# A selective-scan stage with its step inputs in PSUM, halved sums on GpSimd, and two VectorE operations given to ScalarE

### Which function is being tuned?

```python
proj = hidden_states @ W_in + b_in                    # 512 -> 2048
hidden, gate = jnp.split(proj, 2, axis=-1)
conv_out = silu(causal_depthwise_conv(hidden, conv_w, conv_b))
xproj = conv_out @ W_x
dt_in, Bm, Cm = jnp.split(xproj, [128, 144], axis=-1)
delta = softplus(dt_in @ W_dt + b_dt)
A = -jnp.exp(a_log)
def step(h, inp):                                     # 112 steps, 1024 channels, 16 states
    dt_t, B_t, C_t, x_t = inp
    dA = jnp.exp(dt_t[..., None] * A)
    h = dA * h + (dt_t * x_t)[..., None] * B_t[:, None, :]
    y = jnp.einsum('bdn,bn->bd', h, C_t)
    return (h, y)
y = (scan(step) + conv_out * d_param) * silu(gate)
x = x + y @ W_out + b_out
```

### What was edited?

The step inputs dtx (dt times the convolved input) no longer have a tile in SBUF: they are made group by group in the unused ends of the two PSUM buffers of u. GpSimd, after its product by C, adds the upper two states to the lower two in 12 of the 16 units, and TensorE has two matmuls in those units where it had four. ScalarE writes conv * d_param into the bank before a group's matmuls, which all accumulate upon it, and copies the step projection z out of PSUM with its bias. The output bias is added to x by GpSimd at the start; the sums go to a DRAM tensor through a buffer in bc[1] and are read back per batch in place of x. Two lags grow by one, and z, exp and the softplus steps stand elsewhere in the slots.

```diff
@@ -23,17 +23,17 @@
 Q_EPS = 1e-5
-LAGS = (2, 3, 4, 4, 5, 8)
+LAGS = (2, 3, 4, 4, 6, 9)
 SLOTS = dict(
     hid=(0, 0), mix=(3, 4), gate=(6, 7), xp=9, dtp=11, out=(13, 14), last_out=(0, 7),
-    z=12, parts=14, lost=15, res=15, last_res=11, sp=1, dtx=2,
-    kh=2, raw=5, silu=8, kx=10, el=13, ln=15,
-    halved=(),
+    z=12, parts=14, lost=15, res=15, last_res=11, sp=1,
+    kh=2, raw=5, silu=8, kx=10, el=12, ln=15,
+    halved=(0, 1, 2, 3, 4, 5, 6, 7, 8, 11, 13, 15),
     wq=(0, 1, 2, 3))
...
@@ -827,7 +826,6 @@
             z = sb("z", [P, CT, L])
             e = hid[:, :, TAPS - 1:TAPS - 1 + L]
             dt = [sb(f"dt{p}", [P, CT, L]) for p in range(2)]
-            dtx = sb("dtx", [P, CT, L])
             bc = [sb(f"bc{p}", [P, 2, N, L]) for p in range(2)]
             dtin = sb("dtin", [P, L])
             bcT = sb("bcT", [2 * N, L])
...
@@ -838,14 +836,20 @@
             rows = ahead[0:L, 0:B * DM].rearrange("p (b d) -> p b d", b=B)
             vrow = ahead[0:VEC, B * DM:B * DM + DI]
+            bout = y[0][0:L, :, :].rearrange("p c t -> p (c t)")[:, 0:DM]
+            moved = bc[1][0:L, :, :, :].rearrange("p a n t -> p (a n t)")[:, 0:(B - 1) * DM].rearrange("p (b d) -> p b d", b=B - 1)
             pre0, pre1 = bank("pre0"), bank("pre1")
             yb = [bank(f"yb{i}") for i in range(2)]
             u = ctx.enter_context(nc.psum_tensor("u", [P, RU, 1024], F32))
+            dtx = u[:, :, NC * NU * L:(NC * NU + 1) * L]
             v_loaded, alog_loaded, w_hid_loaded, w_gate_loaded, w_x_loaded, w_out_loaded = (
                 sem("v_loaded"), sem("alog_loaded"), sem("w_hid_loaded"), sem("w_gate_loaded"), sem("w_x_loaded"), sem("w_out_loaded"))
             vec_psum, vec_ready, a_exp, a_ready = sem("vec_psum"), sem("vec_ready"), sem("a_exp"), sem("a_ready")
             cleared = sem("cleared")
+            sums_open = sem("sums_open")
+            bout_loaded, moved_ready, moved_stored = sem("bout_loaded"), sem("moved_ready"), sem("moved_stored")
             stats_seen = sem("stats_seen")
             x_in, rest_in, stats_done, mv_done, lnv_done, rstd_ready = (
                 sem("x_in"), sem("rest_in"), sem("stats_done"), sem("mv_done"), sem("lnv_done"), sem("rstd_ready"))
...
@@ -966,11 +970,14 @@
                         if late:
                             sp.wait_ge(x1_ready, last)
                             sp.dma_start(x1_dram[b - 1], x1[:, :]).then_inc(x1_stored, 16)
-                        if this:
+                        if this and not (isinstance(b, int) and b == 0):
                             due(sp, x1_stored, left)
-                            sp.dma_start(x1[:, :], x[b]).then_inc(xr_in, 16)
+                            sp.dma_start(x1[:, :], xb_dram[b]).then_inc(xr_in, 16)
                     spread(0, 0)
+                    sp.wait_ge(moved_ready, B)
+                    sp.dma_start(xb_dram[1:B].rearrange("b t d -> t b d"), moved).then_inc(moved_stored, 16)
+                    sp.wait_ge(moved_stored, 16)
                     run(sp, period)
                     sp.wait_ge(bc_stored, 16 * B)
...
@@ -982,13 +989,21 @@
                                             base=0, pattern=[[-1, P]], channel_multiplier=1).then_inc(ident_ready, 1)
                     pool.wait_ge(ident_ready, 2)
+                    def moved_inputs(b):
+                        dst = x1[:, :] if b == 0 else moved[:, b - 1, :]
+                        nc.gpsimd.tensor_tensor(dst, rows[:, b, :], bout, ALU.add).then_inc(moved_ready, 1)
                     def after_shared(b, k):
                         if isinstance(b, int) and b == B - 1:
                             return
-                        for slot, done in (("parts", sum_done), ("lost", lost_ready), ("sp", dt_ready), ("dtx", dtx_ready)):
+                        for slot, done in (("parts", sum_done), ("lost", lost_ready), ("sp", dt_ready)):
                             if k == (at[slot] - C_LAG - 1) % UNITS:
                                 pool.wait_ge(done, b + 2)
+                        if (k + C_LAG + 1 - INPUT_LAG) % UPC == 0:
+                            ahead = k + C_LAG + 1 - INPUT_LAG
+                            pool.wait_ge(dtx_ready, GROUPS * b + ahead // UPC + 1)
                     def outputs(b, p, k):
...
@@ -998,7 +1013,7 @@
                         i = nc.gpsimd.tensor_tensor(states, states, of_states(bc[p], 1, k), ALU.mult)
                         if k in HALVED:
                             i.then_inc(prod_done, 1)
-                            pool.wait_ge(prod_done, len(HALVED) * b + HALVED.index(k) + 1)
+                            pool.wait_ge(prod_done, len(HALVED) * b + sum(not taken(b, i) for i in HALVED if i < k) + 1)
                             i = nc.gpsimd.tensor_tensor(states[:, :, 0:NU // 2, :], states[:, :, 0:NU // 2, :],
                                                         states[:, :, NU // 2:NU, :], ALU.add)
                         i.then_inc(hc_ready, 1)
...
@@ -1009,6 +1024,12 @@
                             if unit and not taken(unit[0], unit[2]):
                                 outputs(*unit)
+                    pool.wait_ge(bout_loaded, 16)
+                    pool.wait_ge(x_in, 16)
+                    moved_inputs(0)
+                    pool.wait_ge(rest_in, 16)
+                    for b in range(1, B):
+                        moved_inputs(b)
                     run(pool, period)
                 @block.scalar
...
@@ -1064,13 +1085,24 @@
                         due(act, bc_stored, 16 * b)
                         nc.scalar.copy(bcT[:, :], pre1[0:2 * N, P:P + L]).then_inc(xp_ready, 1)
+                    def keep_z(b):
+                        act.wait_ge(conv_ready, b + 1)
+                        for half in range(2):
+                            act.wait_ge(z_psum, 2 * b + half + 1)
+                            for c in range(4):
+                                ct = 4 * half + c
+                                i = nc.scalar.activation(z[:, ct, :], (pre0, pre1)[half][:, c * L:(c + 1) * L],
+                                                         ACT.Identity, bias=vec[:, ct, BDT:BDT + 1])
+                            i.then_inc(z_ready, 1)
                     def exp_of(b, p):
                         act.wait_ge(z_ready, 2 * b + 2)
                         nc.scalar.activation(e, z[:, :, :], ACT.Abs).then_inc(abs_done, 1)
                         act.wait_ge(abs_done, b + 1)
                         nc.scalar.activation(e, e, ACT.Exp, scale=-1.0).then_inc(exp_done, 1)
                         act.wait_ge(exp_done, b + 1)
-                        due(act, dtx_ready, b - 1)
+                        due(act, dtx_ready, GROUPS * (b - 1))
                         due(act, dA_ready, UNITS * (b - 1))
                         nc.scalar.activation(dt[p][:, :, :], e, ACT.Identity, bias=1.0).then_inc(one_done, 1)
...
@@ -1078,6 +1110,15 @@
                         act.wait_ge(one_done, b + 1)
                         act.wait_ge(sum_done, b + 1)
                         nc.scalar.activation(e, dt[p][:, :, :], ACT.Ln).then_inc(ln_done, 1)
+                    def skip_term(b, p, g):
+                        due(act, y_ready, GROUPS * b + g - 1)
+                        for c in range(NC):
+                            ct = NC * g + c
+                            i = nc.scalar.activation(yb[g % 2][:, c * L:(c + 1) * L], conv[p][:, ct, :], ACT.Identity,
+                                                     scale=vec[:, ct, DP:DP + 1])
+                        i.then_inc(skip_ready, 1)
                     def decays(b, p, k):
...
@@ -1094,6 +1135,9 @@
                     def period(b, p, late, this, more):
                         for s in range(UNITS):
+                            unit = unit_at(b, p, s, SUM_LAG, late, this)
+                            if unit and unit[2] % UPC == 0:
+                                skip_term(unit[0], unit[1], unit[2] // UPC)
                             unit = unit_at(b, p, s, DECAY_LAG, late, this)
                             if unit:
                                 decays(*unit)
...
@@ -1198,7 +1246,7 @@
                     def sum_states(b, p, k):
                         g, q = k // UPC, k % UPC
                         if q == 0:
-                            due(pe, y_ready, GROUPS * b + g - 1)
+                            pe.wait_ge(skip_ready, GROUPS * b + g + 1)
                         if taken(b, k):
                             pe.wait_ge(taken_ready, TAKEN.index(k) + 1)
                         else:
...
@@ -1206,19 +1254,18 @@
                         terms = NU // 2 if k in HALVED or taken(b, k) else NU
                         for n in range(terms):
                             i = nc.tensor.matmul(yb[g % 2][:, 0:NC * L].rearrange("p (c t) -> p c t", c=NC), ident[:, :],
-                                                 h[:, k % RH, :, n, :], start=(q == 0 and n == 0),
```

(77 more changed lines are left out.)

### What does the profiler show before the change?

One profiled execution on the slowest core, in us unless ns is written; L12 is line 12 of the kernel. 1 busy time (PEld: TensorE's weight loads), 2 busy tenths in 40 slices (PEclk: granted clock), 3 DMA queues, 4 the chain that ended last, 5 costly groups with the idle time before them and its releaser, 6 DMA issues. The chain is left out here.

```text
span 864.2 us, 14211 instructions
## 1 busy us (share of the span) xinstructions
PE 774.3 (90%) x5104; PEld 660.5 (76%) x5104; DVE 642.3 (74%) x740; ACT 570.4 (66%) x1483; POOL 350.5 (41%) x132
## 2 busy tenths in 40 slices
PE   5879799999999999999998569696999999986996
PEld 5869699799798897997995446594988888864553
DVE  4359999999999999999999997511444434466893
ACT  2569979879879779789598773265433323248783
POOL 0018578587587696695784885000000000000000
PEclk9989899999999999999999899998999999998998
DMA  8510201102002002002003500495101100000100
GB/s 287 175 63 1 97 1 37 72 2 86 22 0 86 21 0 86 21 0 98 9 30 129 188 1 21 106 357 137 32 23 41 46 36 37 1 1 1 32 22 32
DMA packets 17692, 52.64 MB, mean 61 GB/s; under 512 B 2434, under 2 KB 3458, under 8 KB 16116
## 3 DMA queue, kind: packets, MB, share of 16 engines
q1 hardware_dynamic: 17652, 52.11, 17.9%
HBM read 48.32 MB, written 3.78 MB: 60 GB/s over the span
## 5 line engine op out<-in xcount | busy, mean ns | idle before, releaser
L998 POOL TENSOR_TENSOR h<-h,bc 128x896 f32<-128x896 f32 x126 | 349.8, 2778 | 191.7 <-DVE h L1371 126.9
L1090 ACT ACTIVATE dA<-dt,a_neg 128x111 f32<-128x111 f32 x1024 | 292.8, 376 | 44.9 <-DVE h L1371 27.7
L1371 DVE TENSOR_TENSOR_SCAN h<-dA,u 128x896 f32<-128x896 f32 x128 | 257.5, 2012 | 7.2 <-ACT dA L1090 7.0
L1208 PE MATMUL yb<-h,ident 128*128 128x224 f32 x1016 | 217.7, 364 | 34.7 <-POOL h L998 33.9
L1208 PEld LDWEIGHTS yb<-h,ident 128*128 128x128 f32 x1016 | 189.8, 194 | 55.3 <-POOL h L998 36.0
L1362 DVE TENSOR_TENSOR u<-dtx,bc 128x896 f32<-128x896 f32 x128 | 142.5, 1114 | 6.9 <-PE pre L1145 2.5
L1152 PE MATMUL pre<-hT,w_in 128*128 (+1 forms) x1024 | 119.8, 277 | 0.9 <-ACT hT L1027 0.6
L1152 PEld LDWEIGHTS pre<-hT,w_in 128*128 128x128 f32 x1024 | 119.5, 194 | 1.3 <-ACT hT L1027 0.8
L1169 PE MATMUL pre<-hid,diag 128*128 128x112 f32 x512 | 59.3, 275 | 0.0
L1169 PEld LDWEIGHTS pre<-hid,diag 128*128 128x128 f32 x512 | 59.2, 192 | 0.0
L1220 PE MATMUL pre<-w_out,ym 128*112 128x512 f32 x128 | 58.3, 598 | 0.0
(11 more groups left out here) (167 smaller groups left out, 914.9 us busy)
## 6 DMA issues: line engine op xcount, KB each, us to landing
bc<-bc_dram SPq DMA_DIRECT2D x8, 1792.0 KB, 6.5
raw<-in_L_ffn_w_dram SPq DMA_DIRECT2D x2, 4096.0 KB, 30.3
w_in<-in_L_attn_W_in_dram SPq DMA_DIRECT2D x8, 512.0 KB, 8.1
hT<-in_ctx_dram SPq DMA_DIRECT2D x4, 750.0 KB
kv<-in_ctx_dram SPq DMA_DIRECT2D x4, 750.0 KB
w_out<-in_L_attn_W_out_dram SPq DMA_DIRECT2D x1, 2048.0 KB
x<-in_x_dram SPq DMA_DIRECT2D x8, 224.0 KB, 2.5
x_dram<-x SPq DMA_DIRECT2D x8, 224.0 KB, 2.3
```

The lines of the kernel that those rows point to most:

```text
L998: i = nc.gpsimd.tensor_tensor(states, states, of_states(bc[p], 1, k), ALU.mult)
L1090: i = nc.scalar.activation(dA[:, k % RA, (c * NU + n) * L + 1:(c * NU + n + 1) * L], dt[p][:, ct, 1:L], ACT.Exp, scale=a_neg[:, ct, state: ...
L1208: i = nc.tensor.matmul(yb[g % 2][:, 0:NC * L].rearrange("p (c t) -> p c t", c=NC), ident[:, :], h[:, k % RH, :, n, :], start=(q == 0 and n ...
L1371: nc.vector.tensor_tensor_scan(states, dA[:, k % RA, :], u[:, k % RU, 0:NC * NU * L], 0.0, ALU.mult, ALU.add).then_inc(scan_done, 1)
```

### How long did it take before?

| | us |
|---|---|
| median of 3 runs | 864.27 (863.55 to 868.27) |
| profiled execution | 866.07, span 864.2 |
| TensorE busy | 774.3 (90% of the span) |
| VectorE busy | 642.3 (74%) |
| ScalarE busy | 570.4 (66%) |
| GpSimd busy | 350.5 (41%) |
| VectorE busy from 220 to 290 us | 67.4 of 70 |
| ScalarE busy from 150 to 500 us | 60.40 + 60.38 + 57.11 + 56.20 + 58.25 of 350 |
| bias matmuls, 16 records of 634 ns | 8.9 |
| VectorE gating operations, 224 wide | 391 ns each |
| summing matmuls of the scan stage, 1016 records | 217.7 |
| ScalarE, four copies 112 wide with a bias, one after another | 1.05 to 1.09 |

### Did it help?

The edit saved 3.2% of the run time.

The changed kernel takes 839.24 us, the median of 4 runs (832.89 to 841.20), beside 864.62 us before (863.55 to 868.27, 4 runs). The ratio is 0.968, with a 95% interval of 0.963 to 0.972. The profiled execution took 841.20 us with a span of 839.4 us, beside 864.2 before.

What follows compares the result with a forecast made beforehand. VectorE was taken to bound the scan stage, with ScalarE close after the change: 61.0 - 58 = 3 us over about 7.5 periods is 23 us, less 2 at the start, 21 us. Forecast 843 us, 829 to 856.

Steps and rivals of the forecast that it cites:

- VectorE as the pace-setter: Scan stage: VectorE sets the pace, with batches 61.04 us apart and 50 us of each in u products and scans.
- TensorE's lighter load: Scan stage: TensorE sheds 10 of 27 us of summing matmuls and 1.1 us of bias matmul a batch, buying only shorter waits.
- The work taken off VectorE: Per batch: eight skip operations (2.6 us), two z copies of 0.624 us and 1.6 us of waiting go, 5.4 us.
- The forecast need of 56.1 us: Scan stage: the time VectorE would need per batch after the change, about 56.1 us.
- The step product: Scan stage on VectorE: one operation of 1.09 us becomes four of about 0.39, 0.5 us more a batch.
- GpSimd: Scan stage: 16 products of 2.1 us and twelve half-width additions of about 1.1 are 47 us a batch, below VectorE's.
- The strongest rival: Scan stage: u product still holds GpSimd at 3.0 us, batch about 70 us, kernel some 930 us; slower given 0.05.
- ScalarE: Scan stage: busy 51.0 us a batch, it gets sixteen operations of about 0.27, so 55.3, plus waits for dt and TensorE.
- My 58 us for two engines near 56: Scan stage: VectorE and ScalarE, with in-order waits on each other, should settle near 58 us a batch.
- The start: Before the scan stage: some 2 us lost, as normalising waits for GpSimd's additions and ScalarE takes the first z.
- the sum of 21 us: Whole kernel: 23 us gained over the scan stage, less some 2 us at its beginning, 21 us.
- 7.5 batches: Scan stage: the gain of 3 us a batch counted over about 7.5 periods, 23 us.

### Why the prediction's time was right, and which of its steps were not

The forecast was 843 us, 829 to 856, and the kernel took 839.2. The cause of the gain is that the change relieves two engines that both stood near their limit, VectorE and TensorE. A full batch of the scan stage, which is any behind the first, went from 60.6 to 56.5 us. Over seven batches, the first of which gained nothing, that is 24.6 us, and the profiled span fell by 24.8; the end of the stage and what follows it gave 4.7 more, and the start took 4.5.

**VectorE as the pace-setter: half of it.** I wrote that VectorE set the pace and that TensorE's lighter load would buy only shorter waits. This step failed. Before, TensorE was busy 59.8 us of a full batch of 60.6 and VectorE 58.1. With the skip term and z moved to ScalarE and the bias matmul gone, but nothing changed on GpSimd's side, the kernel took 851.1 us: TensorE was busy without a gap, and a full batch took 57.9 us. With all of the change except those moves it took 856.5 us: VectorE was busy 59.0 us of a full batch of 59.9. Only both together give 56.5. The additions on GpSimd are the smaller part of this: with them alone left out, the kernel took 844.1 us at a full batch of 57.9, so they bring 1.4 of the 4.1 us. The bias matmul was out in the run of 851.1 us too, so VectorE's relief by itself was not tried. With the bias matmul in, TensorE's floor was 59.1 us, measured in the kernel before with only the step input moved to PSUM, so that relief could have bought at most 1.5 us a batch.

**The work taken off VectorE: right in direction, too large in size.** I took 5.4 us a batch off the 61.0 between two batches, of which 1.6 were its waits for the step projection z. Putting the skip term and z back cost 3.4 us of a full batch. The wait was for TensorE, not VectorE's work: in that run, where TensorE had fewer summing matmuls and no bias matmul, none of it was left. In the kernel before with only the step input in PSUM, where TensorE had no gap in a full batch, 7.2 of the 11.5 us were left. The durations alone give 2.6 + 1.2 = 3.8; 0.3 us of the rest are VectorE operations that GpSimd's additions lengthened less in that run (step products of 0.68 us, first softplus step 1.33). The forecast need of 56.1 us was near the 55.8 that VectorE was busy, but by other terms: before, it was busy 58.1 us and idle 2.5, and both fell, to 55.8 and 0.7.

**The step product: mis-sized.** I priced each of the four at 0.39 us; they took 0.73. The changed kernel's timeline shows where it went:

```profile
316.95 1.13 POOL L1017 TENSOR_TENSOR h<-h 128x448 f32<-128x448 f32 x1
317.36 0.98 DVE L1395 TENSOR_TENSOR u<-dt,conv 128x224 f32<-128x224 f32 x1
```

The product reads two SBUF tiles, begins while GpSimd adds, and ends 0.26 us after the addition's end at 318.08. Without the additions all 32 products took 0.37 to 0.40 us. With the first softplus step, 1.43 us in place of 1.09, this is 4 x 0.35 + 0.34 = 1.7 us a batch by the means. VectorE was busy 54.4 us of a full batch without the additions and 55.8 with them, about 1.5 us more, and it is the engine with the least idle time there, 0.7 us.

**GpSimd: right.** The product was forecast at 2.1 us and the addition at 1.1; they took 2.09 and 1.13, because the u product reads its step input from PSUM. With this one part of the change in the kernel before, the product took 2.09 us too, and the kernel 857.0 beside 866.8. In the changed kernel:

```profile
301.12 1.10 DVE L1408 TENSOR_TENSOR u<-u,bc 128x896 f32<-128x896 f32 x1
301.38 2.09 POOL L1013 TENSOR_TENSOR h<-h,bc 128x896 f32<-128x896 f32 x1
```

Before, the same pair gave 3.00 us. The strongest rival, that GpSimd would still be held, did not come to pass, but one edit away it does: with the step input in SBUF and the additions kept, the kernel took 897.6 us. The Trainium skill states this in "SBUF — State Buffer", section "Who interferes with whom": a VectorE instruction with two SBUF inputs contends with a GpSimd instruction that reads SBUF, and one with at most one SBUF input, outside the modes that use both ports, does not. The trace agrees, 3.00 against 2.09 us.

**ScalarE: right.** I added 4.3 us to 51.0. It was busy 55.5 us of a full batch of 56.5, and had 11.1 us of waits for the scans ahead of its decays in the whole stage. My 58 us for two engines near 56 was 1.5 too long: they ran beside each other with little loss.

**The start: wrong reason and half the size.** I charged 2 us, partly to GpSimd's additions; it was 4.5. Those additions end at 37.5 us, ten before normalising begins at 47.1. ScalarE's stream shows the order:

```profile
41.89 2.06 ACT L1095 ACTIVATE z<-pre,vec 128x112 f32<-128x112 f32 x8 [1.22 <-PE pre L1242]
43.97 1.28 ACT L1040 ACT_TABLE_LOAD   x1
45.27 0.30 ACT L1040 ACTIVATE lnv<-mv,eps_c 112x7 f32<-112x7 f32 x1
45.58 1.28 ACT L1043 ACT_TABLE_LOAD   x1
46.88 0.21 ACT L1043 ACTIVATE rstd<-lnv 112x7 f32<-112x7 f32 x1
...
47.12 3.28 DVE L1366 TENSOR_SCALAR h<-h,mv,rstd 112x512 f32<-112x512 f32 x7 [11.85 <-ACT rstd L1043]
```

Before, ScalarE loaded its tables while TensorE still projected, and VectorE copied z; the factors rstd were ready 4.5 us sooner:

```profile
39.46 1.28 ACT L1019 ACT_TABLE_LOAD   x1
40.76 0.30 ACT L1019 ACTIVATE lnv<-mv,eps_c 112x7 f32<-112x7 f32 x1
41.08 1.28 ACT L1022 ACT_TABLE_LOAD   x1
42.37 0.21 ACT L1022 ACTIVATE rstd<-lnv 112x7 f32<-112x7 f32 x1
```

Now the loads stand behind z. With them put ahead of it, the first dt came at 50.9 us in place of 53.8, which is 2.9 of the 4.5 us.

That the sum of 21 us came near the measured 25 is partly luck, as its errors leaned both ways. A batch was put at 58 us where a full one took 56.5, which made the gain too small. It was counted over 7.5 batches, where the first gained nothing, six gained 4.1 us each and the end of the stage 2.9. The start was charged 2.5 us too little, and the VectorE operations that GpSimd's additions lengthen stood at nothing, which made it too large. TensorE's relief, left out as a term, was what let VectorE use its own.

### What carries over to other kernels?

Before work is taken from the engine that seems to set the pace, read every engine's busy time over whole periods, without the first: here TensorE stood within a few per cent of VectorE. VectorE's relief with the bias matmul gone gave 1.4%, the relief of TensorE and GpSimd without VectorE's gave 1.2%, everything but the additions 2.7%, and the whole change 3.2%; the intervals of the last two overlap. Do not add up durations for this: one engine's neighbouring records overlap, as when a scan began at 315.43 us, 0.09 before the end of the u product that began at 314.42 and took 1.10. Where GpSimd and VectorE work side by side, look at where each VectorE operand lives; here one input in PSUM freed both engines, and the added GpSimd operations lengthened VectorE operations that still read two SBUF tiles. When an operation moves to ScalarE in a start-up chain, see which table loads then stand behind it.

### What did the runs show of the hardware?

When VectorE and GpSimd hold each other up, the wait is inside the duration of the one that waits, not in the idle time before it. With the step input in SBUF and the additions kept, the u product took 1.09 us at the least, 1.41 in the median and 2.87 at the most, and VectorE's idle time before it was 4.9 us in all, as in the changed kernel. So a wide gap between the shortest and the median time of one shape is its sign. The durations do not simply add up: in that kernel GpSimd's products and additions (47.0 us a batch), the u products (17.6) and VectorE's other operations on two SBUF tiles (about 4.7) would fill 69 us one after another, and a full batch took 65.0. A small part of a recorded duration lies beside the other engine's, as with the step product above, which takes 0.37 us alone and ended 0.26 after the addition. Whether that is all of the difference is not shown.

TensorE's granted clock fell to its lower level, 0.50, from 460 to 490 us in the changed kernel; it began to fall in the ten microseconds ahead of these, in which TensorE was busy 4.7. In the kernel before, the lowest ten microseconds had a mean of 0.66. The three other kernels with the additions had such a stretch too, of 30 to 40 us at 0.50, and none of the three others without them. VectorE kept its pace meanwhile:

```profile
450.00:460.00 10.00, 4.68 (x15) 3.25 (x13) 9.93 (x9) 9.97 (x34) 7.80 (x5) 0.77 0.85 292
460.00:470.00 10.00, 7.15 (x17) 4.88 (x16) 9.89 (x9) 8.28 (x30) 8.48 (x6) 0.50 0.66 244
470.00:480.00 10.00, 5.56 (x12) 3.53 (x12) 9.89 (x9) 7.36 (x26) 9.77 (x7) 0.50 0.02 9
480.00:490.00 10.00, 5.56 (x12) 3.52 (x12) 9.90 (x8) 7.17 (x25) 9.71 (x7) 0.50 0.00 0
```

Without the additions the mean clock was 0.95 from 430 to 500 us, and the stretch from the last dt to the last residual was 4.9 us shorter, 68.7 in place of 73.6. VectorE's own work is 1.4 us of that (busy 64.9 and 66.3 us). Most of the rest is the clock once more, at the very end. From 518 to 523 us the changed kernel had 0.50 again. The kernel with ScalarE's factors ahead of the first z, which has the same code from there on, had 1.00 at this place and took 70.3 us for the stretch. The last twelve summing records and the last eight of the output projection, in the changed kernel and in that one:

```profile
518.10 4.84 PE L1256 MATMUL yb<-h,ident 128*128 128x224 f32 x12 [3.69 <-POOL h L1013]
522.75 4.07 PE L1267 MATMUL pre<-w_out,ym 128*112 128x512 f32 x8
```

```profile
514.03 2.63 PE L1256 MATMUL yb<-h,ident 128*128 128x224 f32 x12 [3.69 <-POOL h L1013]
516.50 3.60 PE L1267 MATMUL pre<-w_out,ym 128*112 128x512 f32 x8
```

That is 2.2 + 0.5 = 2.7 us; without the additions the same records took 2.63 and 3.60 us as well. In the middle of the stage VectorE stayed busy for 9.9 of 10 us at the lower clock. At the end the last residual waits for TensorE, and there the lower clock lengthens the stage.
